# Moving the subtract-and-scale passes of two layer norms from VectorE to GpSimd

## What was changed

GpSimd, after the power of either norm, waits for it, runs one add on a tile of one column (`gate`), and then runs the two subtract-and-scale passes that VectorE ran before. Those who waited for the passes wait on semaphores of their own (`xt_normed`, `x2_normed`); the semaphores of the norm's earlier steps count 3 for each batch in place of 5. GpSimd's passes of the second norm also wait until the transposes of the batch before are done. VectorE's `normalise` and its calls are gone.

```diff
@@ pool
             def stack_setup():
 
-                pool.wait_ge(rstd1_done, 1)
+                pool.wait_ge(xt_normed, NT)
...
             def step(h, a, b):
                 def row_norm():
-                    pool.wait_ge(ln1, 5 * h + 3)
+                    pool.wait_ge(ln1, 3 * (h + 1))
                     nc.gpsimd.tensor_tensor(rstd1[:], rstd1[:], minus_half[:], ALU.pow).then_inc(rstd1_done, 1)
+                    pool.wait_ge(rstd1_done, h + 1)
+                    normalise(xt, mv1, rstd1, xt, xt_normed)
+
+                def normalise(src, mv, rstd, dst, sem_):
+                    nc.gpsimd.tensor_tensor(gate[:], minus_half[:, 0:1], minus_half[:, 0:1], ALU.add)
+                    for t in range(NT):
+                        nc.gpsimd.tensor_scalar(dst[:, t], src[:, t], mv[:, t, 0:1], rstd[:, t:t + 1],
+                                                ALU.subtract, ALU.mult).then_inc(sem_, 1)
 
                 if h is not None:
                     row_norm()
...
                 if h is not None and a is None:
                     setup()
                 if b is not None:
-                    pool.wait_ge(ln2, 5 * (b + 1))
+                    pool.wait_ge(x2_normed, NT * (b + 1))
                     nc.gpsimd.tensor_tensor(x1[:], x1[:], row[:, R_B2:R_B2 + 1, :].to_broadcast([P, NT, D]),
                                             ALU.add).then_inc(x1b2_done, 1)
                 if a is not None:
...
                 graph_difference(2)
                 graph_difference(3)
                 if a is not None:
-                    pool.wait_ge(ln2, 5 * a + 3)
+                    pool.wait_ge(ln2, 3 * (a + 1))
                     nc.gpsimd.tensor_tensor(rstd2[:], rstd2[:], minus_half[:], ALU.pow).then_inc(rstd2_done, 1)
+                    pool.wait_ge(rstd2_done, a + 1)
+                    pool.wait_ge(x2T_psum, a)
+                    normalise(x1, mv2, rstd2, xn2, x2_normed)
                 if h is not None and a is not None:
                     pool.wait_ge(mid_done, 2 * h + 2)
                     pool.wait_ge(k_out, 16 * h)
...
@@ vector, norm_steps
-                dve.wait_ge(sem_, 5 * n + 1)
+                dve.wait_ge(sem_, 3 * n + 1)
...
-            def normalise(n, src, mv, rstd, dst, sem_, pow_done):
-                dve.wait_ge(pow_done, n + 1)
-                for t in range(NT):
-                    nc.vector.tensor_scalar(dst[:, t], src[:, t], mv[:, t, 0:1], rstd[:, t:t + 1],
-                                            ALU.subtract, ALU.mult).then_inc(sem_, 1)
 
...
                 if h is not None and a is None:
-                    normalise(h, xt, mv1, rstd1, xt, ln1, rstd1_done)
...
-                def rows_normalised():
-                    if h is not None and a is not None:
-                        normalise(h, xt, mv1, rstd1, xt, ln1, rstd1_done)
-
                 if b is not None:
 
                     for j in range(NM // 2):
                         dve.wait_ge(gelu_done, NM * b + 2 * j + 2)
                         nc.vector.tensor_copy(hT[0][:, 2 * j:2 * j + 2], hT_f32[:, 2 * j:2 * j + 2]).then_inc(hT_hi, 1)
-                        if j == 0:
-                            rows_normalised()
                         if j == HT_LOW_DVE:
                             dve.wait_ge(hT_hi, NM // 2 * b + j + 1)
                             nc.vector.tensor_tensor(hT[1][:, 2 * j:2 * j + 2], hT_f32[:, 2 * j:2 * j + 2],
                                                     hT[0][:, 2 * j:2 * j + 2], ALU.subtract).then_inc(hT_low_dve, 1)
                     if a is None:
                         edge_counts()
-                else:
-                    rows_normalised()
-                    if a is not None:
-                        weight_parts(4, ow1_f32, ow1)
+                elif a is not None:
+                    weight_parts(4, ow1_f32, ow1)
...
-                if a is not None:
-                    dve.wait_ge(x2T_psum, a)
-                    normalise(a, x1, mv2, rstd2, xn2, ln2, rstd2_done)
...
@@ tensor
-                        pe.wait_ge(ln1, 5 * (h + 1))
+                        pe.wait_ge(xt_normed, NT * (h + 1))
                         transpose_tokens(bk[5], xt).then_inc(xnT_psum, 1)
...
-                    pe.wait_ge(ln2, 5 * (a + 1))
+                    pe.wait_ge(x2_normed, NT * (a + 1))
                     transpose_tokens(bk[2], xn2).then_inc(x2T_psum, 1)
```

More of the change, by code:

```diff
@@ L141, in build @@
         pause = sb("pause", [P, 1])
+        gate = sb("gate", [P, 1])
         warm = sb("warm", [P, 2])
@@ L217, in build @@
         ln1 = sem("ln1")
+        xt_normed, x2_normed = sem("xt_normed"), sem("x2_normed")
         rstd1_done, rstd2_done = sem("rstd1_done"), sem("rstd2_done")
@@ L693, in norm_steps @@
                 last.then_inc(sem_, 1)
-                dve.wait_ge(sem_, 5 * n + 2)
+                dve.wait_ge(sem_, 3 * n + 2)
                 nc.vector.tensor_scalar(rstd[:], mv[:, :, 1], EPS, None, ALU.add).then_inc(sem_, 1)
-            def normalise(n, src, mv, rstd, dst, sem_, pow_done):
-                dve.wait_ge(pow_done, n + 1)
-                for t in range(NT):
-                    nc.vector.tensor_scalar(dst[:, t], src[:, t], mv[:, t, 0:1], rstd[:, t:t + 1],
-                                            ALU.subtract, ALU.mult).then_inc(sem_, 1)
             def rows_out(n):
```

## The computation

```python
def _layernorm(x):
    mu = jnp.mean(x, axis=-1, keepdims=True)
    var = jnp.var(x, axis=-1, keepdims=True)
    return (x - mu) * jax.lax.rsqrt(var + EPS)

normed = _adaln(x, cond, w_adaln1, b_adaln1)   # _layernorm(x) * (1 + scale) + shift
q, k, v = (normed @ w.T + b for ...)           # 16 heads of 16
attn = jax.nn.softmax(scores, axis=-1)         # 256 x 256 for each head
x = x + attn_out @ wo.T + bo
normed = _adaln(x, cond, w_adaln2, b_adaln2)
x = x + gelu(normed @ w1.T + b1) @ w2.T + b2
...
return v + relu(output)    # graph attention: 2 directions, the first 20 nodes as keys, biases from the adjacency
```

## The kernel as it stood

| what | us |
|---|---|
| median of 3 executions | 470.95 |
| lowest and highest of them | 470.38 to 474.27 |
| the profiled execution, its span from first to last instruction | 476.8 |
| TensorE (PE) matmul busy | 418.1 (88%) |
| VectorE (DVE) busy | 374.2 (78%) |
| ScalarE (ACT) busy | 240.0 (50%) |
| GpSimd (POOL) busy | 181.1 (38%) |
| mean granted clock of TensorE, share of full speed | 0.958 |

### One profiled run, no edit

One profiled execution on the slowest core, in us unless ns is written; L12 is line 12 of the kernel. 1 busy time (PEld: TensorE's weight loads), 2 busy tenths in 40 slices (PEclk: granted clock), 3 DMA queues, 4 the chain that ended last, 5 costly groups with the idle time before them and its releaser, 6 DMA issues.

```text
span 476.8 us, 10536 instructions
## 1 busy us (share of the span) xinstructions
PE 418.1 (88%) x3684; PEld 357.5 (75%) x3684; DVE 374.2 (78%) x793; ACT 240.0 (50%) x474; POOL 181.1 (38%) x193
## 2 busy tenths in 40 slices
PE   3738997999889997999799997999799997989995
PEld 3626696868877787869787787779786887669884
DVE  5738765888968887888978888889888886977564
ACT  2406635375635556375626655565536562565323
POOL 8401214233640545244531446054523353044514
PEclk9959997999989998999989999999989998999998
DMA  7891335012710435012801344032700271020000
GB/s 262 308 238 41 128 75 93 2 47 83 159 32 4 127 80 109 1 45 82 187 1 30 96 109 79 1 109 67 138 1 23 82 148 42 15 60 1 24 1 22
DMA packets 27769, 37.55 MB, mean 79 GB/s; under 512 B 2640, under 2 KB 24672, under 8 KB 25952
## 3 DMA queue, kind: packets, MB, share of 16 engines
q1 hardware_dynamic: 27744, 37.22, 30.8%
HBM read 28.68 MB, written 8.40 MB: 78 GB/s over the span
## 4 chain that ended last, share of the span: by engine, by line
PE 42%; issue 17%; DMA 13%; DVE 11%; POOL 9%; SPq 5%; ACT 2%; POOLq 1%; DVEq 0%
PE bk L1142 10%; DMA KS<-k_scratch 10%; PE bk L1027 7%; PE bk L1077 6%; PE bk L1018 4%; POOL s L483 3%; SPq L348 3%; PE bk L1104 3%; PE bk L1036 3%; PE bk L1176 3%; DVE qp L772 2%; PE bk L1052 2%; POOL x L476 2%; POOL acc L472 1%; POOL kp L497 1%
## 5 line engine op out<-in xcount | busy, mean ns | idle before, releaser
L752 DVE TENSOR_REDUCE mx<-bk 128x2 f32<-128x512 f32 x128 | 84.0, 684 | 34.8 <-PE bk L1077 34.5
L621 ACT ACTIVATE PT<-bk 128x512 f32<-128x512 f32 x128 | 71.8, 595 | 29.3 <-PE bk L1104 29.0
L1077 PE MATMUL bk<-KS,QS 97*128 97x256 bf16 x256 | 53.0, 298 | 19.0 <-DMA KS<-k_scratch 12.0
L458 POOL TENSOR_TENSOR adj_i<-adj_i,edge 128x880 f32<-128x880 f32 x8 | 15.4, 1919 | 101.4 <-DVE cnt L789 101.4
L1104 PE MATMUL bk<-QS,KS 99*128 99x256 bf16 x256 | 47.2, 276 | 1.0 <-DMA QS<-mxp 0.6
L483 POOL TENSOR_TENSOR s<-s,mx 128x320 f32<-128x320 f32 x32 | 23.3, 728 | 48.1 <-DVE mx L914 48.1
L1077 PEld LDWEIGHTS bk<-KS,QS 97*128 97x128 bf16 x256 | 18.4, 104 | 28.2 <-issue 18.3
L438 POOL TENSOR_TENSOR hT_lo_part<-hT_lo_part_f,cw 128x512 fp32r<-128x512 f32 x24 | 31.9, 1328 | 17.4 <-DVE cw L814 17.2
L530 ACT ACTIVATE hT_lo_part_f<-bk,col 128x256 f32<-128x256 f32 x64 | 26.8, 472 | 17.9 <-PE bk L1027 17.3
L1176 PE MATMUL bk<-PT,VS 128*32 128x256 f32 x512 | 32.6, 384 | 0.2 <-ACT PT L621 0.2
L1052 PE MATMUL bk<-qkvw_hi 128*128 128x256 f32 x136 | 24.8, 319 | 8.9 <-DMA QS<-q_scratch 8.9
(11 more groups left out here) (157 smaller groups left out, 1143.1 us busy)
## 6 DMA issues: line engine op xcount, KB each, us to landing
adj_i<-in_adj SPq DMA_DIRECT2D x8, 440.0 KB, 3.4
q_scratch<-qp SPq DMA_DIRECT2D x8, 384.0 KB, 3.9
k_scratch<-kp SPq DMA_DIRECT2D x8, 384.0 KB, 2.5
QS<-q_scratch SPq DMA_DIRECT2D x8, 384.0 KB, 4.8
KS<-k_scratch SPq DMA_DIRECT2D x24, 128.0 KB, 6.9
KS<-k_scratch SPq DMA_DIRECT2D x8, 384.0 KB, 7.9
xt<-in_x SPq DMA_DIRECT2D x8, 256.0 KB, 3.1
QS<-q_scratch SPq DMA_DIRECT2D x8, 256.0 KB, 5.9
```

The lines of the kernel that those rows point to most:

```text
L621: nc.scalar.activation(PT[:, n % PT_HEADS].rearrange("p t q -> p (t q)"), ST_BK[n % 2][:], ACT.Exp, scale=SCALE).then_inc(exp_done, 1)
L752: nc.vector.tensor_reduce(mx[:, t, n:n + 2], S_BK[j % 2][:].rearrange("p (h q) -> p h q", h=2), AX_X, ALU.max).then_inc(max_done, 1)
L1077: last = mm(S_BK[j % 2][:, i * L:(i + 1) * L], QS[0:SCORE_K, n + i, t * P:(t + 1) * P], KS[0:SCORE_K, n + i, :], start=True, stop=True)
```

## Timing with the edit

Slower: a run takes 7.2% more time than it did.

The changed kernel takes 507.48 us, the median of four executions, beside 472.61 us for the kernel before on the same chip: a ratio of 1.0722, 95% interval 1.0651 to 1.0793. The profiled execution of the kernel before was, by its span, at the long end of the range of the times (470.38 to 478.5 us), so the two spans, 476.8 and 505.3 us, differ by 28.5 us and not by the full 35. A ratio leaves out executions that ran slow at a lower granted clock, as some of the kernel before did (eight of them on one chip went from 468.17 us at a mean clock of 0.982 to 482.47 us at 0.949), and so can differ from the quotient of the two medians beside it.

The account below looks back on a forecast made before the run. The kp chain through the KS transfer was taken to close each turn of about 52.6 us. A delay of 1.0 to 2.0 us in seven batches gave 7 to 14 us, the last batch under 1 us: 480.5 us, range 475.5 to 486.

Parts of the forecast that it names:

- Which chain ends the turn: End of each loop turn: kp and its KS transfer arrive last; normalise, transpose and first MLP layer about 2.3 us earlier.
- The size of the passes: On GpSimd between the second norm's power and kp: two 128x256 passes claimed to take 0.8 to 1.7 us.
- The gate, with the gaps around it: On GpSimd ahead of kp: the gate operation and one wait on itself, estimated at 0.2 to 0.3 us.
- After KS TensorE runs in order: TensorE behind the KS wait: work moves back only by kp's delay, 1.0 to 2.0 us in each of seven batches.
- The relief buys nothing: VectorE loses two passes costing 1.49 us together, but its chain has 2.3 us to spare, so no gain.
- The last batch: Final batch, which has no kp: its chain through the norm adds under 1 us.

## Review

### Why the prediction was wrong

**The main cause.** The prediction gave 480.5 us (475.5 to 486), and the changed kernel took 507.48 us. The change put 2.7 us of work on GpSimd ahead of the low part of the keys (kp), whose way through scratch (the KS transfer) is what TensorE's score matmuls wait for, once in each of seven batches. With the kernel before left as it was, and idle passes on GpSimd that made kp alone 3.0 us late, the time went to 506.95 us (ratio 1.0804), as much as the change cost (507.48 us, 1.0722).

Of the 28.5 us between the two profiled spans, the delay itself is 7 x 2.69 = 18.8 us. The work behind the wait, part of which runs at TensorE's lower clock level, takes 2.9 us more in the seven turns, KS comes 2.8 us later behind kp, and the last batch adds 4.1 us. The medians differ by 6 us more, as the profiled execution of the kernel before was itself a long one (478.5 us); that this is its clock too is likely but not shown. With the wait filled by idle matmuls, and the clock at 1.00 behind it, the changed kernel took 494.24 us. That is 9 to 13 us less, but not all of it is a cost of the change: the kernel before has such falls of the clock behind most of its own waits.

**Which chain ends the turn: right.** The prediction took kp and its transfer to be what TensorE waits for last, and the normalised rows with the first MLP layer to arrive about 2.3 us earlier. The turn of before shows TensorE idle for 2.29 us until KS, and with kp alone 3.0 us late a turn grew from 52.6 to 56.3 us, so that there was no slack in it.

**The size of the passes: wrong.** The prediction took two passes on GpSimd to be 0.8 to 1.7 us, from a copy (397 ns) and from a tensor_scalar with small rows of another type (846 ns). They took 2.43 us, 1.22 us each. The gate, with the gaps around it, was sized right (0.2 to 0.3 us): it took 0.19 us, and the passes started 0.25 us behind the power. So kp came 2.69 us later and not 1.0 to 2.0, and seven batches cost 18.8 us and not 7 to 14. With this term right alone, the sum would have been about 490 us.

**"After KS TensorE runs in order": wrong as a sum.** The prediction moved everything behind the wait by the delay alone, and put the clock at nothing. But the longer TensorE waits, the more surely it goes on at the lower of its two clock levels: the granted clock of the next 3 us was anything from 0.50 to 1.00 with the waits of 1.9 to 2.4 us of the kernel before, 0.50 in four turns of five with waits of 2.9 to 3.5 us (the first norm's passes alone on GpSimd), and 0.50 or 0.51 in all five with waits of 5.0 to 5.7 us (kp alone late). In the changed kernel the waits were 2.0 to 5.6 us, and it was 0.50 to 0.53 in all five turns. (In all of these TensorE had also stood 1.48 us for the normalised rows some 14 us earlier. In the two with the short waits, 2.0 and 2.3 us, the clock fell behind that wait too; the MLP layer then ran in part at the lower level and used up time that TensorE would else have waited.)

What a fall costs can be read from the stretch from the first score matmul to the next power. It took 36.7 to 36.8 us at the full clock; 38.2 to 38.3 us where the clock was 0.50 for 3 us and about 1 behind them, alike in the kernel before, the changed one and those with the first norm alone or kp alone changed; and about 39.2 us where the next 3 us were at 0.59 to 0.65. The filled wait gave back 9 to 13 us. Of the Trainium skill, TensorE: Matmul & The Clock Gate, section "What's actually happening", says that the clock has two levels and is set by how busy TensorE has been recently; the rows here agree, 0.50 behind the wait and 1.00 once it is filled. The drop could be read ahead of time: the trace of before has it behind most of its waits.

**"The relief buys nothing": wrong, and in the other direction.** With the first norm's passes alone on GpSimd, which lie off both chains, the kernel took 484.85 us beside 478.64 us (ratio 1.0157, 1.0050 to 1.0263). VectorE finished the MLP's activations earlier, and TensorE's wait for KS grew from 1.9 to 2.4 us to 2.9 to 3.5 us in one piece, about half of it because KS itself came 0.45 us later. By the traces about two thirds of the loss lie behind that wait, where the clock was low, and one third is the later KS; no run took either away.

**The last batch: too low.** Without a kp, its rows reach TensorE 3.44 us after the power's start and not 1.60, which is +1.8 us where under 1 us was forecast; to the end of the kernel it is +4.1 us. The granted clock behind this wait was 0.52 from 461 to 465 us and 0.50 to 468 us, where it was 1.00 in the kernel before.

**The order on GpSimd.** Putting kp ahead of the passes again took the kernel to 491.0 us beside 478.64 us (ratio 1.0299). Then the score matmul no longer waits for KS, and the rows with the MLP layer at the lower clock come last. So more than half of the loss was the order, but neither order of the two on GpSimd gives the old time.

**Not settled.** From kp to the first score matmul a turn takes 0.46 us longer than before, most of it in the KS transfer; its cause wasn't sought. A late kp need not be behind it, as it shows too (0.45 us) with the first norm's passes alone on GpSimd, in a run timed apart from these.

### What to carry to other kernels

Before work is moved to an engine with idle time, look at what stands behind it in that engine's order: GpSimd was busy 38% of the time, and the one operation behind the moved passes was the head of the chain that closes the loop. Take the price of the moved operation from the same operation on that engine, or, where the trace has none, let the range cover several times the price of its nearest relative. And where TensorE waits, price the clock behind the wait too: behind waits of over 5 us the matmuls that followed took 2.4 us longer than at the full clock, and in the kernel before, with waits of about 2 us, already 1.4 to 1.6 us in most turns.

### What was not expected of the hardware

GpSimd takes 1222 ns for a subtract-and-scale with two per-partition scalars over 128x256 values (1209 to 1397 ns, 32 of them), where its tensor_tensor of the same shape takes about 745 ns and its copy 398 ns: one input less, and yet the slowest of the three. And doing work sooner can cost time: when TensorE did the three matmuls ahead of KS in one go, the wait behind them was longer in one piece (2.9 to 3.5 us) and the mean granted clock of a whole execution lower (0.942 to 0.952, against 0.948 to 0.972 in the kernel before on the same chip).
